# Results fetched per column, six columns added by the DMA itself, and attention steps at other units, in a kernel of layer norm, attention and mixture of experts

## The chip, the cores and the metric

The kernel runs on one core of a Trainium2 chip. A core has TensorE (PE, matmul), VectorE (DVE), ScalarE (ACT), GpSimd (POOL) and SyncE (SP, which only issues DMAs), each with its own queue of instructions, and 16 DMA engines. Engines wait for each other through semaphores. The metric is the time of one execution on the device, in microseconds (us), as the median of several runs.

## The reference

x has 2 x 1024 rows of 256 numbers. Both branches read its layer norm and are added to it:

```
x    : (2, 1024, 256)
xn   = layernorm(x)
out  = x + attention(xn) + ffn(xn)

attention(x):   # seen as (2, 16384, 16) tokens, width 16, on a 64 x 64 grid of 4 positions
    q, k, v = x @ qkv_w                 # split in two halves of 8 columns
    each half: windows of 1 x 8 or 8 x 1, softmax(q k^T * scale) @ v + depthwise conv(v)
    att  = concat(halves) @ proj_w + proj_b
    tok  = tok + layernorm(att) * ln_w + ln_b        # then transposed back

ffn(hs):        # hs: (2048, 256)
    scores = sigmoid(hs @ gate_weight.T) + bias      # 16 experts in 4 groups
    the best 2 groups, in them the best 6 experts; weights normalised, * 2.5
    y[row] = sum over its 6 experts e of  w[row, e] * (silu(g_e) * u_e) @ down_e.T     # width 176
    y + silu(hs @ shared_gate.T) * (hs @ shared_up.T) @ shared_down.T                  # width 352
```

Each of the 2048 rows goes to 6 of the 16 experts: 12288 pairs of row and expert. How the rows split over the experts is fixed by the inputs.

## The kernel before

**Layout.** The 2048 rows lie in SBUF as 16 columns (TOK) of 128 partitions. yacc[128, 16 x 256] begins as x and gathers everything: the shared expert, the routed results, the attention branch; it is stored at the end. xrow holds the normed rows with the 16 weights of each (XW = 272 numbers a row).

**Stages.** First the layer norm, transposes to xT_hi and xT_lo (a number is split into two parts), the gate's logits. Then 12 units (UNITS) of the shared expert: in each PE does gate_up of unit s + 2 and down of unit s; DVE does mult(u) (silu times up), waits for ACT's copy in_hi, does lo(u) (in_lo), and then what a plan gives it: steps of the routing (ROUTE_PLAN), and steps ("heads") of the attention (HEADS_PLAN: so many at unit u). down(u) needs in_lo of u; gate_up(u) needs mult of u - 2. At units 3, 6, 9 and at the end DVE adds a block of four columns from PSUM into yacc (y_sum); PE's next down waits for it. Between, PE does "QKV jobs", 32 in all; 16 of them early, and 16 after the last down, copied out by ACT and one in four by DVE. The third of these late jobs waits for the last y_sum (y_ok).

**Sorting.** The routing gives every pair (column c, choice k) of a row a slot in a table of 111 tiles (NT) of 128 rows. The table is cut into parts by MARKS: a part holds, for each expert, the tiles that are full by the column of its mark (count rounded down), or, from a later mark on, all tiles begun (rounded up). So tiles can be worked on while later columns are still being sent. READY says for which tile SP must wait for how many sends, DONE how many tiles are in use up to a mark. POOL sends the rows (96 indirect DMAs, one for each column and choice, L562) to xs_dram, paced by the tile loop.

**The tile loop.** For each of the 111 tiles SP loads 128 rows (xg, ring of 7), PE transposes them (L913), does gate and up with the weights of the tile's expert (L923), ACT takes silu (L687), DVE multiplies by up and by the row's weight (middle, L1432), PE transposes that (L939) and does down (L946), ACT copies the result to y_s (ring of 4, L707, counted by y_sb), SP writes it to y_dram (counted by put). Tile t's result is copied in iteration t + 3. PE paces itself by middle of t - 2. DVE puts between two middles: steps of attention (about 1.9 a tile until tile 79; the last step sets att_ok), from tile 88 the projections, from 97 on steps of the last norm (normalise, L1498), and adds of fetched results.

**Fetching.** When the tiles in DONE are written (all four put semaphores), POOL fetches results by slot, an indirect DMA per column and choice (L582), into one of 7 places, each three columns wide; GROUPS sets which columns are fetched together and a fetch here means one choice of one group. A fetch waits until the place's earlier add is done (added). DVE adds place by place into yacc (add_results, L1514), at tiles set by ADD_AT, the rest after the loop. Places other than the first four may be used only once attention is over. At the end SP and ACT store yacc in chunks (OUT_CHUNKS); the stores stand in their queues behind the tile loop.

Of the kernel before, what the change touches and what calls it, by code (L numbers as in the profile page):

```python
# [84 lines left out]


# [4 lines left out]
HEADS_PLAN = {7: 2, 8: 3, 9: 2, 10: 3, 11: 2}  # L91
# [96 lines left out]
def build(nc, x, wall, wexp, consts, out):  # L188
    ctx = ExitStack()
    with ctx:  # L190
# [165 lines left out]
        places = [gat[:, i, :] for i in range(FEW - 1)] + [spare[:, :], sc[:, 0:WIDE * H]] + [prod[:, i, H:H + WIDE * H] for i in range(2)]  # L356
# [131 lines left out]
        def _(pool):  # L488
# [60 lines left out]
            for n in range(TOK * TOP):  # L549
# [17 lines left out]
            def stored(c):  # L567

                for i in range(YRING):
                    pool.wait_ge(put[i], 16 * len(range(i, DONE[c], YRING)))  # L570
# [1051 lines left out]
```

## Time and profile before

| what | us |
|---|---|
| median of 3 runs | 474.61 (473.05 to 475.15) |
| the profiled execution, its own time | 475.02 |
| its span, first to last instruction | 473.2 |
| PE busy | 409.5 (87%) |
| DVE busy | 359.0 (76%) |
| ACT busy | 227.5 (48%) |
| POOL busy | 226.9 (48%) |

The profile gives the busy time of each engine, a table of stages, the chain of work that ended last, and every instruction in order of time with the idle time before it and what released it. The mean granted clock of TensorE was 0.924 of full speed. An average over the span mixes stages: the norm and the units until about 141 us, the tile loop until about 447, and the rest.

### The profile page before, as it was taken

Reading aid. Unit: us, or ns where it says so; the run is one execution under the profiler, and the core shown is the slowest. Engines: PE = TensorE matmul, PEld = TensorE weight load, DVE = VectorE, ACT = ScalarE, POOL = GpSimd, SP = SyncE. Lnnn points to the kernel's source line nnn. Section 1 sums busy time; section 2 is a strip of 40 time slices with the busy share of each in tenths; the row PEclk is TensorE's granted clock in tenths of the full one; section 3 lists DMA queues with packets and bytes.
Section 4 is the critical chain, followed back from the end, with each engine's and each line's share of the span. In section 5 each row is a group of like instructions: output and inputs, shape, how many; then the busy total and the mean of one; then the engine's idle time right before and its main releaser. Section 6 shows DMA issues by size and latency. Waiting matters only on the chain.

```text
span 473.2 us, 7330 instructions
## 1 busy us (share of the span) xinstructions
PE 409.5 (87%) x1981; PEld 317.9 (67%) x1981; DVE 359.0 (76%) x582; ACT 227.5 (48%) x614; POOL 226.9 (48%) x221
## 2 busy tenths in 40 slices
PE   5499978897597999999999899999989999999600
PEld 5497967776494777777777577776767777677400
DVE  2638872158869999999999999999994355589951
ACT  3542433211175454565547766567447644654300
POOL 2520247466624767687300000000787777778772
PEclk9558997799699999999999999999999999999955
DMA  7999953647461666656783233433666996666573
GB/s 192 331 352 373 411 228 118 225 155 248 160 228 48 210 203 196 195 188 202 213 239 114 86 109 93 116 105 104 197 177 193 276 253 178 174 201 178 157 224 89
DMA packets 65957, 91.55 MB, mean 193 GB/s; under 512 B 8448, under 2 KB 57344, under 8 KB 65664
## 3 DMA queue, kind: packets, MB, share of 16 engines
q1 hardware_dynamic: 54144, 63.02, 43.2%
q0 software_dynamic: 9216, 25.96, 18.0%
q10 hardware_dynamic: 2560, 2.10, 1.6%
q8 instruction: 19, 0.31, 0.3%
q14 instruction: 18, 0.15, 0.1%
HBM read 43.48 MB, written 47.57 MB: 192 GB/s over the span
## 4 chain that ended last, share of the span: by engine, by line
PE 68%; DVE 17%; issue 5%; ACT 3%; DMA 3%; SPq 2%; POOL 1%; DVEq 1%; POOLq 0%; ACTq 0%
PE gate L923 24%; PE ps_y L946 18%; PE ps_y L939 5%; PE up L913 4%; PE misc L793 3%; DVE prod L1021 3%; PE ps_y L882 3%; PE misc L822 3%; DVE yacc L1514 2%; PE gate L860 2%; PE misc L973 2%; DMA prod<-y_dram,slot_i 2%; SPq L402 1%; PE up L860 1%; PE ps_y L822 1%
## 5 line engine op out<-in xcount | busy, mean ns | idle before, releaser
L923 PE MATMUL gate<-wrec,xgT 128*128 x444 | 150.6, 462 | 5.2 <-DVE inter_s L1432 4.4
L562 POOL DMA_INDIRECT xs_dram<-xrow,slot_i x96 | 106.1, 1105 | 65.9 <-DMA xs_dram<-xrow,slot_i 27.5
L946 PE MATMUL ps_y<-wrec,interT 88*128 x444 | 114.4, 380 | 0.1
L582 POOL DMA_INDIRECT gat<-y_dram,slot_i x50 | 55.6, 1113 | 115.9 <-DMA y_dram<-y_s 100.3
L923 PEld LDWEIGHTS gate<-wrec,xgT 128*128 128x128 f32 x444 | 75.6, 190 | 30.8 <-issue 7.1
L946 PEld LDWEIGHTS ps_y<-wrec,interT 88*128 88x128 f32 x444 | 75.4, 190 | 7.0 <-issue 0.8
L1432 DVE SCALAR_TENSOR_TENSOR inter_s<-gate,xg,gate_s 128x176 f32<-128x176 f32 x111 | 43.5, 392 | 35.5 <-ACT gate_s L687 33.7
L687 ACT ACTIVATE gate_s<-gate 128x176 f32<-128x176 f32 x111 | 35.3, 318 | 67.9 <-PE gate L923 67.7
L707 ACT ACTIVATE y_s<-ps_y 128x256 f32<-128x256 f32 x108 | 41.4, 383 | 50.3 <-PE ps_y L946 49.8
L939 PEld LDWEIGHTS ps_y<-ident,inter_s 128*88 128x88 f32 x222 | 26.6, 122 | 37.0 <-issue 20.9
L939 PE MATMUL ps_y<-ident,inter_s 128*88 128x128 f32 x222 | 42.4, 273 | 4.5 <-ACT y_s L707 2.7
L913 PE MATMUL up<-ident,xg 128*128 128x128 f32 x222 | 42.4, 272 | 0.0
L694 ACT ACTIVATE interT<-ps_y 88x256 f32<-88x256 f32 x107 | 40.6, 379 | 1.5 <-PE ps_y L939 1.1
L679 ACT ACTIVATE xgT<-up 128x256 f32<-128x256 f32 x107 | 40.4, 379 | 0.2 <-PE up L913 0.2
L913 PEld LDWEIGHTS up<-ident,xg 128*128 128x128 f32 x222 | 31.4, 142 | 11.2 <-issue 0.3
L1021 DVE TENSOR_TENSOR prod<-sc,qkv 128x1024 f32<-128x1024 f32 x32 | 38.1, 1215 | 0.0
L1021 DVE TENSOR_TENSOR sc<-sc,prod 128x1024 f32<-128x1024 f32 x28 | 34.2, 1220 | 0.2
L1021 DVE TENSOR_TENSOR prod<-qkv 128x1024 f32<-128x1024 f32 x28 | 33.7, 1215 | 0.1
L1021 DVE TENSOR_TENSOR qkv<-qkv,prod 128x1024 f32<-128x1024 f32 (+1 forms) x28 | 33.0, 1177 | 0.1
L1298 DVE TENSOR_TENSOR in_lo<-sil,in_hi 128x512 fp32r<-128x512 f32 x10 | 6.9, 691 | 30.6 <-ACT in_hi L634 30.6
L612 ACT ACTIVATE qkv<-misc 128x192 f32<-128x192 f32 x44 | 16.4, 434 | 18.5 <-PE misc L822 18.4
L582 POOL DMA_INDIRECT prod<-y_dram,slot_i x20 | 20.9, 1046 | 6.1 <-issue 5.8
(200 smaller groups left out, 659.3 us busy)
## 6 DMA issues: line engine op xcount, KB each, us to landing
xg<-xs_dram SPq DMA_DIRECT2D x111, 136.0 KB, 2.6
y_dram<-y_s SPq DMA_DIRECT2D x111, 128.0 KB, 2.0
xs_dram<-zrow SPq DMA_DIRECT2D x1, 9384.0 KB, 34.4
wrec<-wexp SPq DMA_DIRECT2D x14, 608.0 KB, 14.9
xs_dram<-zrow SPq DMA_DIRECT2D x14, 408.0 KB, 3.6
xn_dram<-xrow SPq DMA_DIRECT2D x8, 256.0 KB, 3.4
qkv<-xn_dram SPq DMA_DIRECT2D x8, 256.0 KB, 6.1
xs_dram<-xrow,slot_i POOLq DMA_INDIRECT x96, 2.8
```

Of the source, the lines that this page charges most:

```text
L562: nc.gpsimd.indirect_dma_start(xs_dram[0:DONE[max(d for d in DONE if d <= c)] * P, :], bass.IndirectOffsetOnAxis(slot_i[:, o:o + 1], 0), x ...
L582: nc.gpsimd.indirect_dma_start(places[place_of(n)][:, there:there + H], None, y_dram[0:DONE[max(d for d in DONE if d <= first)] * P, :], b ...
L679: nc.scalar.activation(xgT[:, t % 2, :], guB[t % 2][:, 0:H], ACT.Copy).then_inc(xt_sb, 1)
L687: nc.scalar.activation(gate_s[:, t % 2, :], guA[t % 2][:, 0:I], ACT.Silu).then_inc(gate_ok, 1)
L694: nc.scalar.activation(interT[:, t % 2, :], ps_y[0:HALF, t % 2 * 2 * H + H:(t % 2 + 1) * 2 * H], ACT.Copy).then_inc(it_sb, 1)
L707: nc.scalar.activation(y_s[:, t % YRING, :], ps_y[:, t % 2 * 2 * H:t % 2 * 2 * H + H], ACT.Copy).then_inc(y_sb, 1)
L913: last = nc.tensor.transpose(guB[t % 2][:, k * P:(k + 1) * P], xg[:, t % RING, k * P:(k + 1) * P], ident[:, :])
L923: last = nc.tensor.matmul(guA[t % 2][:, 0:2 * I], xgT[:, t % 2, k * P:(k + 1) * P], wrec[:, bass.ds(record + k * 2 * I, 2 * I)], start=(k ...
L939: last = nc.tensor.transpose(ps_y[0:HALF, o:o + P], inter_s[:, t % 2, k * HALF:(k + 1) * HALF], ident[:, :])
L946: last = nc.tensor.matmul(ps_y[:, t % 2 * 2 * H:t % 2 * 2 * H + H], interT[:, t % 2, k * P:(k + 1) * P], wrec[0:HALF, bass.ds(record + KT ...
L1021: do(nc.vector.tensor_tensor(o, a, b, op))
L1432: nc.vector.scalar_tensor_tensor(inter_s[:, t % 2, :], guA[t % 2][:, I:2 * I], xg[:, t % RING, bass.ds(weight, 1)], gate_s[:, t % 2, :], A ...
```

## The change

1. The wait of the fetches. A tile number is worked out per column on the chip: the highest slot of each row in the column (latest), its maximum over the 128 rows (a transpose on PE, a reduction on DVE, column_tiles), shifted right by 7, plus 5 (YRING + 1), spread by a small matmul and copied into needs (column_needs). POOL loads needs[c] into a register and waits for y_sb to reach it: result t is in DRAM when the copy of t + 4 has been made, since that copy waits for the store in its buffer. Four small operations of ACT at the end count on for the last four tiles.
2. Columns 0 to 5 (SUMMED) are no longer added by DVE: their 36 fetches carry an add and go straight to yacc, with at most three in flight (FLIGHT_BACK), as soon as the last sum of y is there. Columns 6 to 15 go by the 7 places as before, in four groups, 24 fetches, and wait for the end of attention; 12 adds are at tiles 92 to 109, 12 after the loop. Columns 12, 13 and 14, 15 are now groups of two (before: two, one, one).
3. MARKS: a mark at 7 comes, the one at 15 goes; the first three marks (FLOORS) round down, where two did. Tile 15 now waits for 42 sends (54 before), tile 27 for 54.
4. Results are written where the tile's rows were (xs_dram, rows 272 numbers apart), y_dram goes.
5. HEADS_PLAN is 4, 4, 2, 1, 1 at units 7 to 11 instead of 2, 3, 2, 3, 2.
6. The first two late QKV jobs (LAST_FIRST) are done before down of unit 11 instead of after it; the second waits for needs_ok where it waited for rows_ok. SP's wait list before the last weights gains until_ps.
7. The last two chunks of output are columns 12, 13 and 14, 15 (before 12 to 14 and 15).

```diff
-MARKS = (5, 9, 12, 14, 15, 16)
+MARKS = (5, 7, 9, 12, 14, 16)
+FLOORS = 3
-READY = {0: MARKS[0] * TOP, MARKS[0] * TOP - NE + 1: MARKS[1] * TOP, MARKS[1] * TOP - NE + 1: TOK * TOP}
+READY = {0: MARKS[0] * TOP} | {before * TOP - NE + 1: mark * TOP for before, mark in zip(MARKS, MARKS[1:FLOORS] + (TOK,))}
...
+LAST_FIRST = range(EARLY_JOBS, EARLY_JOBS + 2)
...
-HEADS_PLAN = {7: 2, 8: 3, 9: 2, 10: 3, 11: 2}
+HEADS_PLAN = {7: 4, 8: 4, 9: 2, 10: 1, 11: 1}
...
-OUT_CHUNKS = ((0, 4), (4, 8), (8, 12), (12, 15), (15, 16))
+OUT_CHUNKS = ((0, 4), (4, 8), (8, 12), (12, 14), (14, 16))
...
-GROUPS = ((0, 3), (3, 6), (6, 9), (9, 12), (12, 14), (14, 15), (15, 16))
+SUMMED = ((0, 3), (3, 6))
+FLIGHT_BACK = 3
+GROUPS = ((6, 9), (9, 12), (12, 14), (14, 16))
...
-for _n in range(24):
-    ADD_AT.setdefault(76 + 14 * _n // 9, []).append(_n)
+for _n in range(12):
+    ADD_AT.setdefault(92 + 14 * _n // 9, []).append(_n)
 def place_of(n):
-    return n % FEW if n < 2 * FEW else n % PLACES
+    return n % PLACES
...
-                sp.dma_start(y_dram[t * P:(t + 1) * P, :], y_s[:, t % YRING, :]).then_inc(put[t % YRING], 16)
+                sp.dma_start(xs_dram[t * P:(t + 1) * P, 0:H], y_s[:, t % YRING, :]).then_inc(put[t % YRING], 16)
...
-            def stored(c):
-                for i in range(YRING):
-                    pool.wait_ge(put[i], 16 * len(range(i, DONE[c], YRING)))
+            def stored(first, last):
+                for c in range(first, last):
+                    need = pool.value_load(needs[0:1, c:c + 1], min_val=YRING + 1, max_val=NT + YRING)
+                    pool.wait_ge(needs_ok, 1)
+                    pool.wait_ge(y_sb, need)
...
+            pool.wait_ge(y_ok, NBLK)
+            pool.wait_ge(needs_ok, 1)
+            order = [(c, k, first, last) for first, last in SUMMED for k in range(TOP) for c in range(first, last)]
+            for n, (c, k, first, last) in enumerate(order):
+                if (c, k) == (first, 0):
+                    stored(first, last)
+                if n >= FLIGHT_BACK:
+                    before, choice, _, _ = order[n - FLIGHT_BACK]
+                    pool.wait_ge(summed[before], 16 * (choice + 1))
+                rows, offsets = rows_of(c, k)
+                nc.gpsimd.indirect_dma_start(yacc[:, c * H:(c + 1) * H], None, rows, offsets, compute_op=ALU.add
+                                             ).then_inc(summed[c], 16)
+            pool.wait_ge(att_ok, 2 * B)
...
+            for t in range(NT - YRING, NT):
+                act.wait_ge(put[t % YRING], 16 * (t // YRING + 1))
+                act.wait_ge(y_sb, t + YRING)
+                nc.scalar.activation(idle[:, :], lane_f[:, :], ACT.Copy).then_inc(y_sb, 1)
...
             for s in range(UNITS):
                 if s + 2 < UNITS:
                     gate_up(s + 2, s)
+                if s == UNITS - 1:
+                    for n in LAST_FIRST:
+                        qkv_job(n)
                 down(s)
...
+                if s == ROWS_AT + 2:
+                    latest_slots()
+                if s == ROWS_AT + 3:
+                    columns_needed()
...
+            def column_tiles():
+                dve.wait_ge(latest_ps, 1)
+                do(nc.vector.tensor_reduce(until[:, :], misc[0][0:TOK, 0:P], AX.X, ALU.max))
+                settle()
+                do(nc.vector.tensor_scalar(until_i[:, :], until[:, :], -1.0, None, ALU.add))
+                settle()
+                do(nc.vector.tensor_scalar(until_i[:, :], until_i[:, :], 7, None, ALU.logical_shift_right))
+                settle()
+                do(nc.vector.tensor_scalar(until[:, :], until_i[:, :], YRING + 1.0, None, ALU.add))
+                settle()
+                nc.vector.tensor_scalar(udiag[:, :], ident[0:TOK, 0:TOK], until[:, 0:1], None, ALU.mult).then_inc(until_ok, 1)
...
+                    for c in range(TILES * b, min(TILES * b + TILES, GROUPS[0][0])):
+                        dve.wait_ge(summed[c], 16 * TOP)
```

DVE's queue from mult of unit 8 to the first steps behind unit 9, before (sil is mult, in_lo is lo, the 128x1024 operations on sc, prod and qkv are heads, yacc is y_sum, w_row and e_row tell the tiles' experts):

```order
L1293 TENSOR_TENSOR sil<-up,sil 128x512
L1298 TENSOR_TENSOR in_lo<-sil,in_hi 128x512
L1287 TENSOR_SCALAR w_row<-misc 1x112
L1288 TENSOR_SCALAR e_row<-misc 1x112
L1021 TENSOR_TENSOR prod<-qkv 128x1024
L1021 TENSOR_TENSOR sc<-sc,prod 128x1024 x2
L1293 TENSOR_TENSOR sil<-up,sil 128x512
L1298 TENSOR_TENSOR in_lo<-sil,in_hi 128x512
L1308 SCALAR_TENSOR_TENSOR yacc<-ps_y,cst,yacc 128x256 x4
L1021 TENSOR_TENSOR prod<-qkv 128x1024 x2
L1293 TENSOR_TENSOR sil<-up,sil 128x512
L1298 TENSOR_TENSOR in_lo<-sil,in_hi 128x512
```

and now, from the heads of unit 8 on:

```order
L1085 TENSOR_TENSOR sc<-sc,prod 128x1024
L1085 TENSOR_TENSOR prod<-qkv 128x1024 x2
L1085 TENSOR_TENSOR sc<-sc,prod 128x1024
L1378 TENSOR_TENSOR sil<-up,sil 128x512
L1383 TENSOR_TENSOR in_lo<-sil,in_hi 128x512
L1393 SCALAR_TENSOR_TENSOR yacc<-ps_y,cst,yacc 128x256 x4
L1360 TENSOR_REDUCE mv<-misc 16x1
L1362 TENSOR_SCALAR until_i<-mv 16x1
L1364 TENSOR_SCALAR until_i<-until_i 16x1
L1366 TENSOR_SCALAR mv<-until_i 16x1
L1368 TENSOR_SCALAR udiag<-ident,mv 16x16
L1085 TENSOR_TENSOR sc<-sc,prod 128x1024
```

A fourth head stands ahead of mult of unit 9, and the five operations of column_tiles stand between y_sum and the heads of unit 9.

The end of POOL's queue, before, from the last fetch of column 14 on (the last group follows in the same pattern):

```order
L582 DMA gat<-y_dram,slot_i 128x256 [waits put3,put2,added,put1,put0]
L582 DMA spare<-y_dram,slot_i 128x256 [waits added]
L582 DMA sc<-y_dram,slot_i 128x256 [waits added]
L582 DMA prod<-y_dram,slot_i 128x256 [waits added] x2
L582 DMA gat<-y_dram,slot_i 128x256 [waits added]
L582 DMA gat<-y_dram,slot_i 128x256 [waits put3,put2,added,put1,put0]
```

and now, from the wait of the last group on (TENSOR_LOAD needs is the load of a column's number):

```order
L586 TENSOR_LOAD needs [waits y_sb,needs_ok]
L586 ISA x2
L621 DMA sc<-xs_dram,slot_i 128x256 [waits added,y_sb,needs_ok]
L621 DMA sc<-xs_dram,slot_i 128x256
L621 DMA prod<-xs_dram,slot_i 128x256 [waits added]
L621 DMA prod<-xs_dram,slot_i 128x256
```

The last fetches were single columns, each behind an add; they are pairs now, and the first waits for y_sb too.

The end of DVE's queue, before, from the last middle on (add_results is L1514, the norm's steps are on qkv and L1498):

```order
L1514 TENSOR_TENSOR yacc<-yacc,gat 128x768
L1021 TENSOR_TENSOR qkv<-qkv,prod 128x256x4
L1021 TENSOR_TENSOR qkv<-qkv 128x256x4
L1498 TENSOR_TENSOR yacc<-yacc,qkv 128x1024
L1514 TENSOR_TENSOR yacc<-yacc,gat 128x768
L1514 TENSOR_TENSOR yacc<-yacc,spare 128x512
L1514 TENSOR_TENSOR yacc<-yacc,sc 128x512
L1514 TENSOR_TENSOR yacc<-yacc,prod 128x512 x2
L1514 TENSOR_TENSOR yacc<-yacc,gat 128x512 x2
```

and now, from the add at tile 109 on (L1602 is add_results, L1586 the norm's step into yacc, L1517 middle):

```order
L1602 TENSOR_TENSOR yacc<-yacc,sc 128x768
L1586 TENSOR_TENSOR yacc<-yacc,qkv 128x1024
L1517 ISA
L1517 SCALAR_TENSOR_TENSOR inter_s<-gate,xg,gate_s 128x176
L1085 TENSOR_TENSOR qkv<-qkv,prod 128x256x4
L1085 TENSOR_TENSOR qkv<-qkv 128x256x4
L1586 TENSOR_TENSOR yacc<-yacc,qkv 128x1024
L1602 TENSOR_TENSOR yacc<-yacc,prod 128x512 x2
L1602 TENSOR_TENSOR yacc<-yacc,gat 128x512 x3
```

The last add inside the loop is now that at tile 109, ahead of a norm step into yacc; the next add, the 128x512 one, stands behind the last norm step.

## Rows read from the trace of the kernel before

**Rows 1.** The page: the chain that ended last, share of the span by engine.

```profile
PE 68%; DVE 17%; issue 5%; ACT 3%; DMA 3%; SPq 2%; POOL 1%; DVEq 1%; POOLq 0%; ACTq 0%
```

**Rows 2.** Table of stages: us, busy (instructions) of PE, PEld, DVE, ACT, POOL; PEclk, DMA, GB/s.

```profile
300.00:325.00 25.00, 24.68 (x118) 17.97 (x117) 24.77 (x30) 16.48 (x43) 0.00 (x0) 1.00 0.36 104
...
375.00:400.00 25.00, 25.00 (x134) 18.47 (x134) 12.89 (x23) 11.43 (x32) 19.22 (x19) 1.00 0.86 235
...
450.00:473.00 23.00, 0.00 (x0) 0.00 (x0) 7.92 (x17) 0.00 (x0) 11.30 (x12) 0.50 0.55 157
```

**Rows 3.** Timeline of the end: start, us, engine, line, operation; idle before and its releaser.

```profile
445.49 1.90 DVE L1498 TENSOR_TENSOR yacc<-yacc,qkv 128x1024 f32<-128x1024 f32 x1
...
446.86 0.38 ACT L707 ACTIVATE y_s<-ps_y 128x256 f32<-128x256 f32 x1 [0.48 <-PE ps_y L946]
...
447.52 0.96 DVE L1514 TENSOR_TENSOR yacc<-yacc,gat 128x768 f32<-128x768 f32 x1
...
463.70 0.95 POOL L582 DMA_INDIRECT prod<-y_dram,slot_i  x1 [0.30 <-issue]
...
466.58 0.43 DVE L1514 TENSOR_TENSOR yacc<-yacc,prod 128x256 f32<-128x256 f32 x1 [0.42 <-DMA prod<-y_dram,slot_i]
```

**Rows 4.** The same view for POOL: its first fetch.

```profile
330.32 1.66 POOL L582 DMA_INDIRECT gat<-y_dram,slot_i  x1 [100.26 <-DMA y_dram<-y_s]
```

**Rows 5.** The line of the fetches, L582: from issue to landing.

```profile
DMA to landing us min/median/max: 2.7/3.5/6.9
```

**Rows 6.** Timeline of PE: gate matmuls of tiles 62, 78, 82 and 83.

```profile
302.28 1.35 PE L923 MATMUL gate<-wrec,xgT 128*128 x4
...
342.91 1.35 PE L923 MATMUL gate<-wrec,xgT 128*128 x4
...
355.40 1.45 PE L923 MATMUL gate<-wrec,xgT 128*128 x4 [0.82 <-DVE inter_s L1432]
...
357.99 1.35 PE L923 MATMUL gate<-wrec,xgT 128*128 x4
```

**Rows 7.** Timeline of the end again: gate of tile 109 and copy of result 106.

```profile
437.61 1.35 PE L923 MATMUL gate<-wrec,xgT 128*128 x4
...
440.08 0.38 ACT L707 ACTIVATE y_s<-ps_y 128x256 f32<-128x256 f32 x1 [0.49 <-PE ps_y L946]
```

**Rows 8.** Timeline of DVE in units 7, 8 and 11.

```profile
103.84 1.22 DVE L1021 TENSOR_TENSOR sc<-qkv 128x1024 f32<-128x1024 f32 x1
...
107.68 0.69 DVE L1298 TENSOR_TENSOR in_lo<-sil,in_hi 128x512 fp32r<-128x512 f32 x1 [0.76 <-ACT in_hi L634]
...
125.07 0.69 DVE L1298 TENSOR_TENSOR in_lo<-sil,in_hi 128x512 fp32r<-128x512 f32 x1 [0.76 <-ACT in_hi L634]
```

**Rows 9.** Timelines of PE and of DVE: the last down, the last sum of y.

```profile
125.82 0.58 PE L882 MATMUL ps_y<-w_hi,in_hi 128*128 128x256 f32 x1 [3.84 <-DVE in_lo L1298]
...
128.78 1.66 DVE L1308 SCALAR_TENSOR_TENSOR yacc<-ps_y,cst,yacc 128x256 f32<-128x256 f32 x4 [0.75 <-PE ps_y L882]
```

**Rows 10.** Timeline of DVE: two small operations, each on the result before it.

```profile
145.18 0.22 DVE L1083 TENSOR_SCALAR mx<-prow,ident 2x16 f32<-2x16 f32 x1
145.43 0.22 DVE L1085 TENSOR_SCALAR mx<-mx,ident 2x16 f32<-2x16 f32 x1
```

**Rows 11.** Table of stages around the last down, columns as in rows 2.

```profile
122.00:124.00 2.00, 0.00 (x0) 0.00 (x0) 2.00 (x3) 0.00 (x0) 0.58 (x2) 0.50 0.61 213
...
132.00:134.00 2.00, 2.00 (x11) 2.00 (x10) 1.35 (x3) 1.44 (x5) 1.70 (x2) 1.00 0.97 372
```

**Rows 12.** Timeline of DVE: an add among the steps of attention, and a late middle.

```profile
344.18 0.95 DVE L1514 TENSOR_TENSOR yacc<-yacc,gat 128x768 f32<-128x768 f32 x1
...
348.62 0.39 DVE L1432 SCALAR_TENSOR_TENSOR inter_s<-gate,xg,gate_s 128x176 f32<-128x176 f32 x1
```

**Rows 13.** DMA issues: line, engine, KB each, median us from issue to landing.

```profile
xg<-xs_dram SPq DMA_DIRECT2D x111, 136.0 KB, 2.6
y_dram<-y_s SPq DMA_DIRECT2D x111, 128.0 KB, 2.0
```

More of the change, by code:

```diff
@@ L301, in build @@
         put = [sem(f"put{i}") for i in range(YRING)]
+        summed = [sem(f"summed{c}") for c in range(GROUPS[0][0])]
         got = [sem(f"got{i}") for i in range(PLACES)]
+        latest_ok, latest_ps, until_ok, until_ps, needs_ok = (
+            sem("latest_ok"), sem("latest_ps"), sem("until_ok"), sem("until_ps"), sem("needs_ok"))
         added = sem("added")
@@ L353, in by_lane @@
             return table[ROWS * b:ROWS * (b + 1), :].rearrange("(c r) w -> r c w", c=C)[r]
[L356 removed]
+        places = [gat[:, i, :] for i in range(3)] + [spare[:, :], sc[:, 0:WIDE * H]] + [prod[:, i, H:H + WIDE * H] for i in range(2)]
         def bank(n):
@@ L572, in _ @@
+            pool.wait_ge(att_ok, 2 * B)
             for n, (first, last, k) in enumerate(FETCHES):
-                if k == 0 and first in DONE:
-                    stored(first)
+                if k == 0:
+                    stored(first, last)
                 if before_at(n) is not None:
                     pool.wait_ge(added, before_at(n) + 1)
-                elif n >= FEW:
-                    pool.wait_ge(att_ok, 2 * B)
                 for c in range(first, last):
-                    o, there = c * KEEP + k, (c - first) * H
-                    nc.gpsimd.indirect_dma_start(places[place_of(n)][:, there:there + H], None,
-                                                 y_dram[0:DONE[max(d for d in DONE if d <= first)] * P, :],
-                                                 bass.IndirectOffsetOnAxis(slot_i[:, o:o + 1], 0)).then_inc(got[place_of(n)], 16)
+                    rows, offsets = rows_of(c, k)
+                    there = (c - first) * H
+                    nc.gpsimd.indirect_dma_start(places[place_of(n)][:, there:there + H], None, rows, offsets
+                                                 ).then_inc(got[place_of(n)], 16)
@@ L847, in expert_rows, with latest_slots, columns_needed @@
                                  skip_group_check=True).then_inc(erow_ps, 1)
+            def latest_slots():
+                pe.wait_ge(latest_ok, 1)
+                pe.wait_ge(rows_ok, 2)
+                nc.tensor.transpose(misc[0][0:TOK, 0:P], latest[:, :], ident[:, :]).then_inc(latest_ps, 1)
+            def columns_needed():
+                pe.wait_ge(until_ok, 1)
+                nc.tensor.matmul(misc[0][:, P:P + TOK], all1[0:TOK, :], udiag[:, :], start=True, stop=True,
+                                 skip_group_check=True).then_inc(until_ps, 1)
             def gate_up(u, between):
@@ L980, in _ @@
             pe.wait_ge(m_ok, UNITS)
-            for n in range(EARLY_JOBS, QKV_JOBS):
+            for n in range(EARLY_JOBS + len(LAST_FIRST), QKV_JOBS):
                 qkv_job(n)
@@ L1288, in tile_experts, with column_needs @@
                 nc.vector.tensor_scalar(e_row[:, :], misc[0][0:1, 384:384 + RT], float(H), None, ALU.add).then_inc(rows_ok, 1)
+            def column_tiles():
[9 more added lines that the diff above has]
+                nc.vector.tensor_scalar(udiag[:, :], ident[0:TOK, 0:TOK], until[:, 0:1], None, ALU.mult).then_inc(until_ok, 1)
+            def column_needs():
+                dve.wait_ge(until_ps, 1)
+                nc.vector.tensor_copy(needs[:, :], misc[0][0:1, P:P + TOK]).then_inc(needs_ok, 1)
             def mult(u):
@@ L1530, in _ @@
                     tile_experts()
+                if u == ROWS_AT + 3:
+                    column_tiles()
+                if u == ROWS_AT + 4:
+                    column_needs()
                 for _ in range(HEADS_PLAN.get(u, 0)):
```

28 lines of the change are left out of this document (19 added, 9 removed).

## The prediction, on record before the result

> **What bounds the kernel now.** I read the chain that ended last first, then the table of stages, then the end in order of time, then backwards to what the end was waiting for. The chain is 68% TensorE (PE) and 17% VectorE (DVE) [rows 1]. The stages show why that is not the whole story: PE is busy 25.00 of 25 us in 375 to 400 and 24.68 in 300 to 325, but after 450 it does nothing, and the kernel still runs for 23 us. In those 23 us GpSimd (POOL) is busy 11.30 and DVE 7.92 [rows 2]. So there are two bounds one after the other: a tile loop paced by PE, and a tail paced by POOL.
>
> The tail in order of time [rows 3]: the last result tile is copied at 446.86 us, DVE adds what was fetched, and POOL is still issuing fetches, one per column and choice, the last at 463.70. It takes 0.95 us plus 0.30 of issue, 1.25 us each. The last add starts at 466.58 (2.88 us after the issue), takes 0.43 and so ends at 467.01; the outputs end the span at 473.2, 6.2 us later. POOL is late because it began late: its 96 fetches start at 330.32, after 100.3 us of waiting for the write of tile 68 [rows 4]; (463.70 - 330.32) / 95 = 1.40 us per fetch, little of it waiting. In the middle there is a third, small bound: where DVE's first adds of fetched rows fall into the last stretch of attention, PE loses time (below).
>
> **When the results are there.** Routing the reference's inputs by hand, the sixteen experts get 1198, 1505, 1630, 0, 30, 104, 30, 117, 426, 196, 396, 242, 1899, 792, 1812 and 1911 rows: 103 tiles in use of 111. With the new marks, the last tile that a column needs is 55 for columns 0 to 4, 56, 56, 60, 61 for 5 to 8, 78, 79, 80 for 9 to 11, then 91, 92, 100 and 102. The new wait asks y_sb for that number plus 5. So the first fetches need y_sb at 60, the copy of result 59. That copy follows the gate matmul of tile 62 (302.28 us) [rows 6] by what result 106 shows: gate 109 at 437.61, its y_s at 440.08, over at 440.46, 2.85 after the gate [rows 7]. So they start at about 305.1, 25 us earlier than 330.32.
>
> **Part 1, the front (units 7 to 11), a cost.** DVE sets the pace there: each unit is mult, 0.76 us of waiting for ScalarE, in_lo, then heads (attention steps) of about 1.2 us each [rows 8], and PE sits idle 3.84 us before the last down [rows 9]. In the trace, in_lo of unit 7 ends at about 103.84 and in_lo of unit 11 at 125.76; in between lie heads 2+3+2+3 = 10. The change has 4+4+2+1 = 11 there, +1.2. It adds column_tiles (five small dependent operations) and column_needs (one): by rows of small dependent operations, 0.22 us with starts some 0.2 apart [rows 10], 1.1 + 0.2. Sum: in_lo of unit 11 comes 2.5 us later, at 128.3. What gives back: PE does two of the late QKV jobs in that gap, so it may come into the last down at full clock. Down began at 125.82 and was over when the sum of y began at 128.78, at a granted clock of 0.50, of the two levels the 1.2 GHz one [rows 9, 11]; at full clock its 12 matmuls would take half, 1.4. I do not count on it, since PE stands idle longer still ahead of it: +1.0 to +2.8 for the end of down. The two jobs save nothing more, because job 18 waits for the last sum of y, 1.66 us of DVE after down, which jobs 16 and 17 used to hide [rows 9]; PE will now stand idle for it, and may keep the half clock in the following 14 jobs. I take **+2.2 us** and keep 0.8 to 5. The waits on needs_ok cost nothing: needs is ready before the head of unit 10. The new conditions on SyncE's queue (until_ps) are met before d_ok. The matmuls for counts have the same forms with fewer columns: nothing.
>
> **Part 2, the loop up to tile 92, a gain.** Gate matmuls of successive tiles are 2.49 us apart where nothing interferes (the 300 to 325 stretch is all but full [rows 2]; so are tiles 62 to 69), but from 342.91 (tile 78) to 355.40 (tile 82) four tiles take 12.49 where 9.96 would do; 357.99 is tile 83 [rows 6]. The cause is in DVE's rows: three adds at 344.18 and after, 0.95 each, in tiles that already carry two attention steps (2.35); the middle of tile 78 slips to 348.62, and the gate of 80 waits for it [rows 12]. Without the adds I walk DVE forward by the same durations: middle of 77 at 344.2, of 78 at 346.9, of 79 at 349.5, of 80 at 352.0, each before PE needs it. From 342.91, five tiles at 2.49 end at 355.36 instead of 357.99: **-2.6 us**. The first add is now at tile 92. In the projections PE is full (25.00 of 25) and DVE half idle [rows 2], so twelve adds from 92 to 109 hide there. At tile 109 an add and the 1.90 us yacc operation now stand together, so middle of 110 comes 0.9 later; the last fetches do not hang on it. Tiles 15 to 38 wait for fewer scatters than before, and no row shows PE waiting for a tile's load: nothing.
>
> **Part 3, the adding fetches.** 36 fetches add into yacc with three in flight. The trace has no such operation. From below, 1.25 us each as a plain fetch's issue; from above, by landing: plain ones land in 2.7 / 3.5 / 6.9 us (min, median, max) [rows 5], and three in flight make 6.9 / 3 = 2.3. I take 1.5 (nearest to the median row, 3.5, with some more for reading the destination): 305 + 36 x 1.5 = 359. Plain fetches then fill seven places (21 x 1.25 = 26, until 385) and wait for adds from tile 92 on (DVE at about 391). So the path is covered by some 6 us there, and by more later; the price per adding fetch from which DVE begins to wait is (391 - 4 - 3.5 - 305) / 36 = 2.2 us. Cost on the path: 0. Results stored at rows of 1088 instead of 1024 bytes apart: xg loads of that pitch land in 2.6 us and y stores in 2.0 [rows 13], with four buffers (10 us) of cover: 0.
>
> **Part 4, the tail, the main gain.** In the trace's clock: fetch 18, the first of columns 14 and 15, waits for y_sb at 107 (result 106, over at 440.46 [rows 7]) and for add 11, in tile 109 (440.7): 440.9 to 443.4. Fetch 19 needs the place of add 12. This stands in DVE's queue behind the last steps of the norm, of which the last starts at 445.49, just as the add at 447.52 does in the rows [rows 3], and at 512 wide ends 0.7 later: 448.2. So POOL idles 5 us, and then issues 10 more fetches, 448.2 + 9 x 1.27 = 459.6 for the last (1.25 to 1.31 is what the rows of the tail give). It lands by 462.5, the add of 512 columns is 0.69: 463.2, against 467.01 before: -3.8. The last output carries two columns instead of one: I add 0.3. ScalarE's outputs start some 3 us later, behind four waits for stores, which 13 us until the last add cover. **-3.5 us.**
>
> **Sum.** 473.2 + 2.2 - 2.6 - 3.5 = 469.3 us of span; the profiled execution ran 475.02, so 1.8 lie around the span: 471.1. The median of the runs is 474.61, 0.4 below the profiled one: **470.7 us**. About 0.5% (2.4 us) is what a measurement of this kernel can tell from no change; I forecast -3.9.
>
> **Rivals.** (a) *The front costs its full price.* PE keeps the half clock through down and the 14 jobs. Half the rate costs their 42 matmuls 0.1 us each (0.32 instead of 0.22 apart), 4.2 in all, of which the trace already has 0.6: +2.5 + 3.6 = 6 at worst, +5 typically instead of +2.2: 473.5, no change to tell. For it: the clock is at 0.50 in 122 to 124 and until 132 [rows 11]. Against: it is full from 132, in the midst of the jobs. (b) *The tail gives more*: if the places free earlier than I think, the last fetch is bound by y_sb alone, 440.9 + 11 x 1.27 = 454.9, 4.7 earlier still: 466.0. Against it stands the order of DVE's queue. (c) *The adding fetches are slow*, the case on the slower side. If three in flight don't overlap, each takes at least 3.5 us, 36 of them until 431; 60 plain fetches at 1.25 then end at 506 and the kernel at about 515. At 2.6 us each they end at 399, DVE waits some 12 us in the tiles 92 and on with PE behind it, and the time is about 481. The point from which it decides is the 2.2 us above; 6.9 us of landing is just beyond it. (d) *An adding fetch lands in twice a plain one's time*: 7.0 us, 2.33 each, all issued by 389; the first plain one lands at 396, 5 us after DVE wants it, of which DVE's idle of some 2 us a tile takes most: 472. The Trainium skill (Collectives: The Full Stack, The bandwidth ceiling) says that a reduce in the DMA engine is slower because "the add needs two source reads", about half the rate; no row of this trace shows an adding DMA. (e) *The waits per column let nothing go early*, because a column's last tile lies later than I worked out: with the last group waiting for all tiles and the four ticks behind them, its fetches run from about 450 to 464, the tail gains nothing, and the time is 474. The rows of each expert are fixed by the inputs, so this has little for it.
>
> **How the numbers follow.** My forecast, 469 to 472.5: 0.5. (a), with the gain of the loop or of the tail falling short by two: 0.22, 472.5 to 476. (b): 0.11. (c): 0.10, nearly all above 477. (d) 0.05, in the forecast's own neighbourhood, 472. (e) 0.02. Leaving out (c), (e) and the far end of (b), the range is 467 to 476. Faster by over 0.5% (below 472.2): 0.5 less its edge, (b), and half of (d), 0.60. Within 0.5%: 0.25. Slower: 0.15.
>
> **What would show it.** Right: POOL's first adding fetch at 305 to 310; 36 of them in under 70 us; gates at 2.49 apart between tiles 77 and 84; POOL idle for some 5 us after the first fetch of the last group and its last issue near 460; the first gate of the loop one to four us later than before. Wrong: DVE waiting at tile 92 for a fetch (then c), PE at 0.50 beyond the late QKV jobs (then a), or no idle of POOL between the fetches 18 and 19 (then b).

## The result, and the profile after

The changed kernel takes 482.06 us in the median (479.24 to 483.18, 10 runs), the kernel before 474.05 (472.44 to 478.91, 10 runs). The ratio is 1.0152, with a 95% interval of 1.012 to 1.0184: slower by 1.5%, where 470.7 and faster had been forecast, and outside the range of 467 to 476. The profiled execution took 481.08 us, its span is 479.3. A few executions of the kernels here were slower as a whole; they count in the medians and ranges, not in the ratios.

The page of the changed kernel, chain of work that ended last and the costliest groups (line, engine, operation, count, busy us, mean ns of one, idle before):

```profile
PE 54%; POOL 14%; DVE 11%; issue 8%; DMA 7%; ACT 3%; SPq 2%; POOLq 1%; DVEq 0%; ACTq 0%
...
L608 POOL DMA_INDIRECT yacc<-xs_dram,slot_i x36 | 66.9, 1858 | 90.4 <-issue 86.6
...
L621 POOL DMA_INDIRECT gat<-xs_dram,slot_i x30 | 33.4, 1114 | 10.0 <-issue 8.8
```

Of before, PE had 68% of the chain and POOL 1% [rows 1]; now POOL has 14% and PE 54%. L608 is the line of the 36 fetches that add, L621 that of the others. One adding fetch keeps POOL busy for 1858 ns in the mean (median 1542); the 30 plain ones into gat take 1114 in the mean (median 949), as before, where the last one took 0.95 us [rows 3].

POOL in order of time (start, us, engine, line; idle before). Rows 1 and 2 are the first adding fetches, 3 and 4 stand where attention ends, 5 is the first plain fetch, 6 the last:

```profile
307.17 2.22 POOL L608 DMA_INDIRECT yacc<-xs_dram,slot_i  x1 [77.44 <-issue]
309.70 2.20 POOL L608 DMA_INDIRECT yacc<-xs_dram,slot_i  x1 [0.30 <-issue]
...
350.94 2.40 POOL L608 DMA_INDIRECT yacc<-xs_dram,slot_i  x1 [0.30 <-issue]
353.64 1.54 POOL L608 DMA_INDIRECT yacc<-xs_dram,slot_i  x1 [0.30 <-issue]
...
388.14 1.00 POOL L621 DMA_INDIRECT gat<-xs_dram,slot_i  x1 [1.15 <-issue]
...
470.71 0.94 POOL L621 DMA_INDIRECT gat<-xs_dram,slot_i  x1 [0.30 <-issue]
```

The first one starts at 307.17, where 330.32 was the start before [rows 4]: the waits per column let the fetches go early. But the 36 take (388.14 - 307.17) / 36 = 2.25 us each, 60 plain ones follow without a pause to speak of, and the last is issued at 470.71, where 463.70 was the last before [rows 3]. The last add of DVE, which stood at 466.58 before, is now this one:

```profile
473.54 0.69 DVE L1602 TENSOR_TENSOR yacc<-yacc,gat 128x512 f32<-128x512 f32 x1 [1.87 <-DMA gat<-xs_dram,slot_i]
```

It ends at 474.23, 7.2 us later than before (467.01), and the span ends 5.1 after it. The table of stages (us, busy of PE, PEld, DVE, ACT, POOL, then granted clock, DMA share, GB/s) shows POOL full in the stages where it was to have time in hand:

```profile
325.00:350.00 25.00, 24.97 (x120) 18.18 (x119) 24.86 (x30) 12.88 (x42) 21.95 (x11) 1.00 0.85 164
350.00:375.00 25.00, 25.00 (x132) 18.92 (x131) 5.32 (x11) 18.17 (x57) 19.63 (x13) 1.00 0.96 209
...
450.00:479.00 29.00, 0.00 (x0) 0.00 (x0) 7.29 (x11) 0.20 (x1) 16.77 (x17) 0.50 0.55 152
```

POOL is busy 21.95 of 25 us in 325 to 350, with 11 fetches; PE loses nothing there. And from tile 92 on, DVE waits for fetches, in its own timeline three of twelve:

```profile
393.46 0.96 DVE L1602 TENSOR_TENSOR yacc<-yacc,gat 128x768 f32<-128x768 f32 x1 [4.68 <-DMA gat<-xs_dram,slot_i]
...
422.28 0.96 DVE L1602 TENSOR_TENSOR yacc<-yacc,gat 128x768 f32<-128x768 f32 x1 [2.30 <-DMA gat<-xs_dram,slot_i]
...
437.29 0.96 DVE L1602 TENSOR_TENSOR yacc<-yacc,spare 128x768 f32<-128x768 f32 x1 [2.50 <-DMA spare<-xs_dram,slot_i]
```

One correction to the text ahead of the prediction: the block of POOL's queue of before that is shown there holds all six fetches of column 14 and the first of column 15, not only the last fetch of column 14.

### The profile page after: what moved, and what is told of

The parts are those of the page before. It is cut to its first block, busy times and chain, and to the rows that moved or that the text cites. A ratio compares the mean times of both kernels' runs of the same rounds, so it can differ in the third digit from the quotient of the medians.

```text
span 479.3 us, 7376 instructions
## 1 busy us (share of the span) xinstructions
PE 409.7 (85%) x1983; PEld 318.5 (66%) x1983; DVE 347.5 (73%) x571; ACT 228.6 (48%) x618; POOL 261.4 (55%) x221
## 4 chain that ended last, share of the span: by engine, by line
PE 54%; POOL 14%; DVE 11%; issue 8%; DMA 7%; ACT 3%; SPq 2%; POOLq 1%; DVEq 0%; ACTq 0%
PE gate L987 18%; PE ps_y L1010 13%; POOL gat L621 5%; POOL yacc L608 4%; PE ps_y L1003 4%; PE up L977 3%; PE misc L865 3%; PE ps_y L938 3%; PE misc L836 3%; DMA yacc<-xs_dram,slot_i 3%; POOL prod L621 3%; DMA gat<-xs_dram,slot_i 2%; PE gate L916 2%; PE up L916 2%; DVE sc L1085 2%
## 5 line engine op out<-in xcount | busy, mean ns | idle before, releaser
L577 POOL DMA_INDIRECT xs_dram<-xrow,slot_i x96 | 111.7, 1163 | 57.9 <-DMA xs_dram<-xrow,slot_i 28.8
L608 POOL DMA_INDIRECT yacc<-xs_dram,slot_i x36 | 66.9, 1858 | 90.4 <-issue 86.6
L1517 DVE SCALAR_TENSOR_TENSOR inter_s<-gate,xg,gate_s 128x176 f32<-128x176 f32 x111 | 43.3, 391 | 34.6 <-ACT gate_s L725 33.4
L621 POOL DMA_INDIRECT gat<-xs_dram,slot_i x30 | 33.4, 1114 | 10.0 <-issue 8.8
L1602 DVE TENSOR_TENSOR yacc<-yacc,gat 128x768 f32<-128x768 f32 (+1 forms) x12 | 9.9, 823 | 20.3 <-DMA gat<-xs_dram,slot_i 20.2
```

Source lines behind the costliest of these rows:

```text
L577: nc.gpsimd.indirect_dma_start(xs_dram[0:DONE[max(d for d in DONE if d <= c)] * P, :], bass.IndirectOffsetOnAxis(slot_i[:, o:o + 1], 0), x ...
L608: nc.gpsimd.indirect_dma_start(yacc[:, c * H:(c + 1) * H], None, rows, offsets, compute_op=ALU.add).then_inc(summed[c], 16)
L621: nc.gpsimd.indirect_dma_start(places[place_of(n)][:, there:there + H], None, rows, offsets).then_inc(got[place_of(n)], 16)
L1517: nc.vector.scalar_tensor_tensor(inter_s[:, t % 2, :], guA[t % 2][:, I:2 * I], xg[:, t % RING, bass.ds(weight, 1)], gate_s[:, t % 2, :], A ...
```

## Experiments

Theory A: **POOL's queue is the path.** An adding fetch costs POOL itself 1.85 to 2.7 us instead of 1.25 (its busy time and the 0.30 to the next), and 36 of them push all 60 later ones back. Rivals: B, the front or the last group in pairs; C, the landing of adding fetches, with three in flight.

**e1, the same without the add.** Columns 0 to 5 are only copied, that part of the sum is left out.

```diff
-                nc.gpsimd.indirect_dma_start(yacc[:, c * H:(c + 1) * H], None, rows, offsets, compute_op=ALU.add
+                nc.gpsimd.indirect_dma_start(yacc[:, c * H:(c + 1) * H], None, rows, offsets
```

> The changed kernel, but the 36 fetches of columns 0 to 5 only copy (each overwrites its column of yacc) and do not add, so this part of the sum is left out; bytes, waits and order are the same. Theory A (POOL's queue: an adding fetch costs POOL 1.85 to 2.7 us instead of 1.25, 36 of them push all 60 later ones back): the 36 take 36 x 1.3 = 47 us from 307, are over by 355, POOL idles some 5 us behind the first fetch of the last group, its last issue starts at about 460 instead of 470.7, and the time is 468 to 472 against 474 of the kernel before. Theory B (the front, or the last group in pairs, costs the time): the end stays at 478 to 482.

Measured: 470.01 us (468.92 to 471.95), ratio to before 0.989 (0.9841 to 0.9939). The line of the adding fetches in the changed kernel (ns min/median/max), and the same line here:

```profile
L608 POOL DMA_INDIRECT yacc<-xs_dram,slot_i x36: 1532/1542/2403, 307.2 to 385.4; - x36
...
DMA to landing us min/median/max: 3.9/4.9/7.0
```

```profile
L608 POOL DMA_INDIRECT yacc<-xs_dram,slot_i x36: 943/953/2753, 309.8 to 363.2; - x36
...
DMA to landing us min/median/max: 2.8/3.6/4.8
```

POOL's median goes from 1542 to 953 ns, landing from 4.9 to 3.6 us. The end in POOL's timeline: it idles for DVE's add before the second fetch of the last group, and issues its last at 460.54.

```profile
443.59 1.13 POOL L621 DMA_INDIRECT sc<-xs_dram,slot_i  x1 [0.30 <-issue]
448.25 1.34 POOL L621 DMA_INDIRECT prod<-xs_dram,slot_i  x1 [3.53 <-DVE yacc L1602]
...
460.54 1.04 POOL L621 DMA_INDIRECT gat<-xs_dram,slot_i  x1 [0.30 <-issue]
```

B falls: the front, the pairs, the waits per column and the results at the rows' place are all still in this kernel, and it is faster than before. The only thing that went is the add in the DMA, worth 12 us (482.06 - 470.01). Whether it costs POOL's own time (A) or landing (C), e1 does not tell, since both fell; e2 and e7 do.

**e2, six in flight** (columns 0 to 5 as one group, so that two adds to one column still never run together).

```diff
-SUMMED = ((0, 3), (3, 6))
-FLIGHT_BACK = 3
+SUMMED = ((0, 6),)
+FLIGHT_BACK = 6
```

> The changed kernel with columns 0 to 5 as one group and six adding fetches in flight instead of three. Theory A (POOL's own time per adding fetch): the rate of issue stays at 2.2 us, 36 end at 386 to 388, no change, 480 to 483. Theory C (landing of an adding fetch, 4.9 us in the median, 7.0 at most, sets the rate through the three in flight): POOL goes down to about 1.3 us per fetch and the time to 470.

Measured: 477.97 us (475.87 to 483.23), ratio to before 1.005 (1.0017 to 1.0083). POOL now never waits for a landing, and yet needs 1.83 to 2.7 us a fetch:

```profile
L608 POOL DMA_INDIRECT yacc<-xs_dram,slot_i x36: 1532/1542/2400, 311.4 to 385.5; - x36
...
DMA to landing us min/median/max: 3.8/4.8/6.7
```

The 36 take 387.37 - 311.39 = 76.0 us instead of 81.0. Of these 5.0 us, 2.3 are waits for landing (1.73, 0.61, 0.80 and 0.35 in the changed kernel, less the 0.30 that stands between any two), 1.9 are shorter busy times of POOL (65.0 us for the 36 instead of 66.9), and 0.85 is a gap before the first plain fetch that the profile puts down to nothing. Against this the first fetch starts 1.9 us later after the gate of tile 62, since POOL now loads six columns' numbers before it instead of three. So C has a part, 2.3 us by POOL's rows, where A had said none; the medians differ by 4.1. The other 8 (477.97 to the 470.01 of e1) remain when no landing is waited for: they are POOL's own time. I did not expect C's part, since landing of 4.9 divided by three is below 1.84; single landings reach 7.0.

**e4, the old attention plan.**

```diff
-HEADS_PLAN = {7: 4, 8: 4, 9: 2, 10: 1, 11: 1}
+HEADS_PLAN = {7: 2, 8: 3, 9: 2, 10: 3, 11: 2}
```

> The changed kernel with the attention steps at units 7 to 11 as before (2, 3, 2, 3, 2). By the sum of the prediction one head less stands ahead of in_lo of unit 11: the first gate of the tile loop comes 1.2 us earlier, and POOL's first adding fetch too. Theory A: the end moves with the start of the fetches, by 1 us or less: 480 to 482. Theory B: if the front's heads are the cause, the end falls by 4 us or more.

Measured: 482.22 us (480.93 to 483.78), 1.0145 (1.0093 to 1.0198): no difference to the changed kernel. Counted from in_lo of unit 7 (103.33 here, 100.46 in the changed kernel), the first adding fetch comes 205.4 us later instead of 206.7, as expected (the first gate only 0.4 earlier, not 1.2), and the last issue 370.1 later against 370.3. The plan of heads is not the cause.

**e5, the adding fetches after attention.**

```diff
             pool.wait_ge(y_ok, NBLK)
+            pool.wait_ge(att_ok, 2 * B)
             pool.wait_ge(needs_ok, 1)
```

> The changed kernel, but the 36 adding fetches also wait for the end of attention (about 351 us), so that VectorE is half idle while POOL issues them. Theory A1 (POOL takes 1.54 us busy for an adding fetch by itself, and the 2.27 of the first nineteen come from VectorE being full beside it): every one takes 1.54 + 0.30, 36 of them 67 us, until 419; 60 plain ones at 1.35 follow until 500, the time is about 509 to 514. Theory A2 (the 2.27 comes from something of the first fetches themselves, not of VectorE): 2.25 each, until 432, the time about 522 or more. In either case a start 44 us later moves the end by 30 us or more, which it would not if POOL's queue were not the path.

Measured: 519.55 us (two runs), 1.0948 (1.0893 to 1.1003). POOL's first two adding fetches and the first plain one:

```profile
357.19 1.62 POOL L609 DMA_INDIRECT yacc<-xs_dram,slot_i  x1 [126.76 <-issue]
359.11 1.54 POOL L609 DMA_INDIRECT yacc<-xs_dram,slot_i  x1 [0.30 <-issue]
...
427.91 1.00 POOL L622 DMA_INDIRECT gat<-xs_dram,slot_i  x1 [0.30 <-issue]
```

All 36 but the first are busy 1.53 to 1.56 us. While attention runs and DVE is full, the changed kernel shows 2.20 to 2.40 for 14 of its first 19, with a median of 2265 ns. That is A1 and not A2: it is not something of the first fetches themselves. The time was 519.55, not 509 to 514, because POOL started at 357.19 instead of 351 and took 70.7 us for the 36 instead of 67 (it waited four times for a landing, 4.2 us beyond the 0.30); the 60 plain ones follow without a pause. DVE, in order, waits at tile 92 for the first plain fetch, and PE behind it stood still for 37 us:

```profile
435.16 0.79 PE L1035 MATMUL misc<-prow,ones 2*128 2x512 f32 x1 [37.21 <-DVE qkv L1551]
```

That is the wait of rival (c), DVE at tile 92 with PE behind it, at full size. It did not set the end, since POOL's queue ran on beside it.

**e7, the copy of e1, begun late.**

```diff
             pool.wait_ge(needs_ok, 1)
+            pool.wait_ge(y_sb, 73)
```

> The kernel of e1 (columns 0 to 5 fetched as a plain copy, that part of the sum left out), with its first fetch held back until y_sb is 73, where the kernel before began (about 332 us instead of 309.8). Theory A (what counts is when POOL is through with the first 36, whatever delays it): 36 x 1.5 = 54 us, until 386, as late as in the changed kernel, and so its time, 478 to 481 instead of 470. If something else of the adding fetches slows the end (their landings in yacc, contention), this one stays near 472.

Measured: 489.43 us (two runs), 1.0313 (1.0262 to 1.0365).

```profile
343.28 0.98 POOL L609 DMA_INDIRECT yacc<-xs_dram,slot_i  x1 [112.81 <-ACT y_s L746]
...
396.48 0.95 POOL L622 DMA_INDIRECT gat<-xs_dram,slot_i  x1 [0.57 <-issue]
...
477.88 0.95 POOL L622 DMA_INDIRECT gat<-xs_dram,slot_i  x1 [0.30 <-issue]
```

The direction is A's, the size was wrong: y_sb reaches 73 only at 343.28, not at 332 as I had put it (the kernel before waits for 69 tiles written, not for 73 copies), so the plain ones start at 396.48, later than in the changed kernel, not at 386. The 36 took 53.2 us, as expected (54). No add in the DMA is left here, and the kernel is slower than with it: what counts is when POOL is through.

Set side by side, the profiles of all nine kernels show it (e3 and e6 follow below). The executions differ by up to 5 us in when they reach the tile loop, as the gates of tile 78 show, here in the changed kernel and in e1:

```profile
342.68 1.35 PE L987 MATMUL gate<-wrec,xgT 128*128 x4
...
345.21 1.35 PE L987 MATMUL gate<-wrec,xgT 128*128 x4
```

So the last issue is also given from the first gate matmul of tile 62, after which the first fetch can go.

| kernel | gate of tile 62 | first plain fetch | last fetch issued | between | last issue, from that gate | median us |
|---|---|---|---|---|---|---|
| e1, copy | 304.57 | 365.54 | 460.54 | 95.0 | 156.0 | 470.01 |
| e6, two columns (84 plain) | 303.78 | 339.64 | 459.86 | 120.2 | 156.1 | 471.02 |
| e3, three columns (78 plain) | 307.06 | 359.63 | 465.96 | 106.3 | 158.9 | 473.02 |
| before (96 plain) | 302.28 | 330.32 | 463.70 | 133.4 | 161.4 | 474.05 |
| e2, six in flight | 304.30 | 387.37 | 469.30 | 81.9 | 165.0 | 477.97 |
| changed kernel | 301.95 | 388.14 | 470.71 | 82.6 | 168.8 | 482.06 |
| e4, old heads | 303.51 | 390.69 | 473.40 | 82.7 | 169.9 | 482.22 |
| e7, copy late | 303.97 | 396.48 | 477.88 | 81.4 | 173.9 | 489.43 |
| e5, after attention | 303.94 | 427.91 | 509.44 | 81.5 | 205.5 | 519.55 |

In every one the median is 312 to 316 us more than the last issue counted from that gate: the time follows POOL's last issue, over 50 us of range. Sixty plain fetches take 82 us whenever they begin, 82.6 / 59 = 1.40 from one start to the next, but for e1, in which POOL waits for DVE's adds. With the 156.0 of e1 as what the rest of the kernel allows, the first 36 must be through 156.0 - 82.6 = 73.4 us after the gate. The first one starts 5.2 after it, so 68.2 us are left, 1.9 each. They took 81.0, 2.25 each, and the 12.8 above that are the 12 us of the medians.

**e3, half as many adds in the DMA.** Columns 0 to 2 only; 3 to 5 through the places, 18 adds of DVE from tile 84.

```diff
-SUMMED = ((0, 3), (3, 6))
+SUMMED = ((0, 3),)
...
-GROUPS = ((6, 9), (9, 12), (12, 14), (14, 16))
+GROUPS = ((3, 6), (6, 9), (9, 12), (12, 14), (14, 16))
...
-for _n in range(12):
-    ADD_AT.setdefault(92 + 14 * _n // 9, []).append(_n)
+for _n in range(18):
+    ADD_AT.setdefault(84 + 14 * _n // 9, []).append(_n)
```

> The changed kernel with only columns 0 to 2 added by the DMA (18 fetches), columns 3 to 5 through the places with six more adds of DVE, adds from tile 84 on. Theory A: 18 x 2.4 = 43 us from 307, so 350; then 78 plain fetches at 1.35, of which the 66 ahead of the last group are over by about 441; POOL's last issue starts near 460, the time is 469 to 473, faster than both kernels. Theory B: 478 to 482. If the six added adds hold up PE between 84 and 92, some us more than A says.

Measured: 473.02 us (470.72 to 478.65, 12 runs), 0.9953 (0.9924 to 0.9983). That is 9 us better than the changed kernel, as A says, and just above what was expected (469 to 473). In its profile, of an execution 4 us above the median, POOL stands idle 3.87 us for the end of attention and has 78 plain fetches left then. They keep it busy to the end: its last issue is at 465.96, not near 460:

```profile
353.49 2.27 POOL L608 DMA_INDIRECT yacc<-xs_dram,slot_i  x1 [0.30 <-issue]
359.63 1.00 POOL L621 DMA_INDIRECT gat<-xs_dram,slot_i  x1 [3.87 <-issue]
```

**e6, a version built on this.** Columns 0 and 1 added by the DMA, two in flight; the first four fetches into places (they don't need the end of attention) before it; 24 adds of DVE from tile 80 on.

```diff
-SUMMED = ((0, 3), (3, 6))
-FLIGHT_BACK = 3
-GROUPS = ((6, 9), (9, 12), (12, 14), (14, 16))
+SUMMED = ((0, 2),)
+FLIGHT_BACK = 2
+GROUPS = ((2, 4), (4, 6), (6, 9), (9, 12), (12, 14), (14, 16))
...
-for _n in range(12):
-    ADD_AT.setdefault(92 + 14 * _n // 9, []).append(_n)
+for _n in range(24):
+    ADD_AT.setdefault(80 + 14 * _n // 11, []).append(_n)
...
-            pool.wait_ge(att_ok, 2 * B)
             for n, (first, last, k) in enumerate(FETCHES):
+                if n == 4:
+                    pool.wait_ge(att_ok, 2 * B)
```

> A kernel built on theory A: only columns 0 and 1 are added by the DMA (12 fetches, two in flight), the first four fetches into places (8 of the plain ones) go before the end of attention, the rest after; DVE adds 24 of 36 from tile 80 on, one each 1.27 tiles. POOL: 12 x 2.6 = 31 us from 308, until 339; 8 plain ones until 350; 76 left at 1.33, of which 64 ahead of the last group's second fetch are over by 440, so POOL waits again for adds near 445 and its last issue is at 460. Theory A: 469 to 472, faster than the kernel before by 3 to 5 us. If the denser adds of DVE between 97 and 109 hold PE up, 1 to 3 us of that are lost.

Measured: 471.02 us (467.91 to 474.94, 12 runs), 0.9917 (0.9888 to 0.9945): faster than both kernels, by 0.8% than before. POOL waits again for an add near 445, and its last issue is at 459.86:

```profile
444.22 1.02 POOL L622 DMA_INDIRECT gat<-xs_dram,slot_i  x1 [0.30 <-issue]
447.45 1.33 POOL L622 DMA_INDIRECT spare<-xs_dram,slot_i  x1 [2.21 <-DVE yacc L1603]
...
459.86 0.94 POOL L622 DMA_INDIRECT gat<-xs_dram,slot_i  x1 [0.30 <-issue]
```

## Why the prediction was wrong, by its own steps

**What bounds the kernel**: right. A PE-paced loop, then a tail of POOL; e1, e5 and e7 move POOL's queue and the end follows.

**Part 1, the front, +2.2**: right in mechanism and nearly in size. The two in_lo of DVE, of units 7 and 11, start 23.76 us apart, where 125.07 less 103.23 (103.84 less the 0.61 that in_lo stands ahead) was 21.84 before [rows 8]: +1.9 for the forecast 2.5.

```profile
100.46 0.69 DVE L1383 TENSOR_TENSOR in_lo<-sil,in_hi 128x512 fp32r<-128x512 f32 x1 [2.40 <-ACT in_hi L672]
...
124.22 0.69 DVE L1383 TENSOR_TENSOR in_lo<-sil,in_hi 128x512 fp32r<-128x512 f32 x1 [0.76 <-ACT in_hi L672]
```

PE did not keep the half clock (0.50, of the two levels 1.2 GHz) through the late jobs. At 122 to 124 it is at 0.50, from 126 on at 1.00, so rival (a) did not come as it was described:

```profile
122.00:124.00 2.00, 2.00 (x10) 2.00 (x10) 1.46 (x2) 0.44 (x1) 1.51 (x1) 0.50 1.09 372
...
126.00:128.00 2.00, 1.52 (x13) 1.32 (x11) 0.49 (x3) 0.44 (x2) 1.70 (x2) 1.00 0.18 70
...
130.00:132.00 2.00, 2.00 (x10) 2.00 (x10) 0.73 (x3) 0.96 (x3) 0.00 (x0) 1.00 0.98 379
```

From in_lo of unit 7 to the first gate it is 39.6 us, 38.2 before, +1.4. From the gate of tile 0 to that of tile 5 it is then 15.2 us instead of 14.0, so 2.6 in all. That second part was not in the forecast: the clock falls to 0.50 once more, in tile 2, where it stayed at 1.00 before, though PE stood idle there for 2.81 us now and for 2.74 before. The gate matmuls of that tile take 2.71 us instead of 1.45. The first two lines are of the changed kernel, the others of before:

```profile
145.96 2.71 PE L987 MATMUL gate<-wrec,xgT 128*128 x4 [2.81 <-DVE inter_s L1517]
146.00:148.00 2.00, 2.00 (x4) 1.24 (x5) 2.00 (x3) 0.00 (x0) 1.22 (x2) 0.50 0.27 70
...
147.26 1.45 PE L923 MATMUL gate<-wrec,xgT 128*128 x4 [2.74 <-DVE inter_s L1432]
146.00:148.00 2.00, 0.74 (x3) 0.54 (x4) 1.39 (x2) 0.00 (x0) 0.22 (x1) 1.00 0.00 1
```

So the total of 2.6 for 2.2 is in part luck: less came from the front, and 1.2 from a second stretch of half clock. e1 and e4 show the same stretch (0.50 at 150 to 152), so the order of the heads is not its cause; what lowered the clock stays open. In e4, with one head less there, the end did not move beyond the scatter of its runs.

**Part 2, the loop, -2.6**: exact. The first gate, and those of tiles 77 and 83:

```profile
140.07 1.45 PE L987 MATMUL gate<-wrec,xgT 128*128 x4 [0.42 <-ACT xgT L717]
...
340.19 1.35 PE L987 MATMUL gate<-wrec,xgT 128*128 x4
...
355.13 1.05 PE L987 MATMUL gate<-wrec,xgT 128*128 x3
```

355.13 - 340.19 = 14.94 us for six tiles; before, tile 83 stood at 357.99 and five tiles from 342.91 took 15.08 where 12.45 would have done [rows 6].

**Part 3, the adding fetches, cost 0**: this is the step that failed, twice. First its size. I took 1.5 us each, between 1.25 (a plain fetch's issue) and 2.3 (landing by three), "nearest to the median row, 3.5". Both ends spoke of how fast a plain fetch is issued or lands; that an add in the DMA could cost POOL more time to issue was not among the bounds' reasons, and the value lay near the wrong one. It was 2.25: 1.86 of POOL busy in the mean (2.27 in the median of the first nineteen, beside a full DVE, 1.54 for the others), 0.30 between, and 0.09 of other gaps, most of it waits for landings. Second, the threshold. The 2.2 us from which DVE begins to wait looked only at the first add at tile 92. POOL's backlog behind it was left out: 50 plain fetches stand ahead of the one that waits for add 12, and they cost 1.40 us each, not 1.25; 1.40 per fetch stood in my own first part. With the prediction's own numbers the point is (448.2 - 50 x 1.40 - 305.1) / 36 = 2.0 us; with the measured ones it is 1.9, as worked out under the table. And the whole time above it, not what DVE's idle time leaves, goes to the end: 81.0 - 68.2 = 12.8 us. At tile 92 DVE waited 4.68 us, too, and PE's last gate lies 38.6 us behind that of tile 96, against 35.7 before; but this does not add to the end, since in e2 it is 35.7 again and the last issue still comes when POOL's queue is through.

Rival (d), with 2.33 us each and all issued by 389, had nearly the rate and the time that were measured (2.25, 388.14), for another reason: landing rose only from 3.5 to 4.9 us. Its price of 472 was too low by 10, because it left out the same backlog. Rival (c) had the wait of DVE at tile 92 and a time close to the measured one (481), but for 2.6 us each, by landings that don't overlap, and got 0.10; the measured 2.25 sufficed for that time, so its agreement is luck. One sign misled: no idle of POOL between fetches 18 and 19 was to point to (b), the faster rival. It came (0.30 us before fetch 19), and meant that POOL was late.

The sentence of the Trainium skill (Collectives: The Full Stack, The bandwidth ceiling) on the two source reads of an add, which the page takes from large transfers of a collective, agrees in direction with the landing (4.9 us against 3.6 of the copies in e1), not in its factor of about two, and says nothing of what bound here, POOL's own time.

**Part 4, the tail, -3.5**: right as far as it went, which e1 shows since there the add does not stand in the way. Forecast for the second fetch of the last group 448.2, for the last issue 459.6, for the end of the last add 463.2. Measured in e1: 448.25, 460.54, and 464.08 for the end of this add:

```profile
463.39 0.69 DVE L1602 TENSOR_TENSOR yacc<-yacc,gat 128x512 f32<-128x512 f32 x1 [1.13 <-DMA gat<-xs_dram,slot_i]
```

The sum of all other parts, 470.7, is close to what e1 measured, 470.01. With the 12.8 us of Part 3 it is 483.5 against 482.06.

**Tile numbers**: the tiles are borne out as far as the start hangs on them, but its time came true only by luck. The first adding fetch was at 307.17, where 305.1 plus 2.2 for the front was forecast. But this execution was early, with in_lo of unit 7 at 100.46 instead of 103.23, and POOL started 5.2 us after the gate of tile 62, not 2.85. That distance is 5.2 in e1, e3 and e4 too (three columns), 4.6 in e6 (two columns) and 7.1 in e2 (six): by these distances I estimate that loading the columns' numbers costs an idle POOL about 0.6 us a column, which the forecast had at nothing. Rival (e) is out; (b) did not occur either.

**Chances**: 0.15 for slower was too little. The one operation that the trace did not show was repeated 36 times on the engine that bounds the tail; an unknown of that kind, with its break-even inside the bounds (2.2 by the prediction, 2.0 by its own numbers, in 1.25 to 2.3), deserved more, by my judgement a third.

## What to carry to other kernels

Moving work from one engine into a DMA is not free for the engine that issues the DMA: look at the issuer's queue to its end, not at the first one who waits. Where a cost is not in the trace, ask of every engine that touches the operation (issuer, DMA, consumer) what it might pay, and work out the break-even for the whole queue behind it. The early start was worth something only as long as POOL had time in hand; e6, with 12 adding fetches instead of 36, kept it and gained 0.8%.

## What the runs showed of the hardware

An indirect fetch of 128 rows of 1 KB that adds keeps POOL busy 1.54 us where DVE is mostly idle (e5, and the changed kernel after attention), one that copies 0.95 (the median in e1). The packets of the software queue (q0) rise with it, from 9216 in the kernel before and in e1 (192 indirect DMAs, 48 each) to

```profile
q0 software_dynamic: 12672, 25.96, 21.7%
```

3456 more, 96 for each of the 36: three times a plain one's. Beside a full DVE (24.86 of 25 us) the adding fetch takes 2.27 us, beside a mostly idle one (5.32 of 25 us in 350 to 375) 1.54, from the 20th on without exception; the copying one in e1 has a median of 0.97 from 307 to 353, while DVE is full, with single ones up to 2.75. e5 shows that the slow ones go with the stretch and not with being the first: issued behind attention, all are at 1.54. DVE's load is what differs most between the stretches, but no run changed it alone. That it slows POOL, how, and whether the tripled packets are what POOL pays for, no run here settles.
